# One more instruction in an inverse square root, and another order of two kinds of work on GpSimd, in an attention and expert kernel

## The chip, the cores and the metric

The kernel runs on one core of a Trainium2 chip. The core has five engines that run their own instruction streams and wait for each other on semaphores: TensorE (PE; its weight loads are listed as PEld), VectorE (DVE), ScalarE (ACT), GpSimd (POOL) and SyncE (SP, which here issues DMAs). The metric is the device time of one execution in microseconds (us); the time of a kernel is the median of its runs.

## The reference

For x of shape 16 x 128 x 128 (16 batches of 128 rows, 128 columns):

```python
xn = ln(x, g_norm)
q = (xn @ Wq)          # 16 heads of 64
k, v = split(xn @ Wkv) # one key and one value head, shared by all heads
k, v = concat(null_kv, k), concat(null_kv, v)          # 129 keys
q = l2norm(q) * q_scale;  k = l2norm(k) * k_scale
sim = einsum(q, k) * 8 + attn_bias                     # bias from a small MLP over positions
sim = where(causal or masked, -max, sim)
out = ln(concat_heads(softmax(sim) @ v) @ Wout, g_out)
# mixture of experts on `out`: one shared expert, and the best 2 of 7 routed ones
x = x + shared(out) + sum over 2 experts of weight * expert(out)
```

Each `l2norm` and `ln` needs 1 / sqrt of a sum of squares or of a variance per row.

## The kernel before

**Stages.** Up to about 46 us weights and inputs are loaded, x is normalised, keys and values are made for all batches, and the first experts' weights are turned and split. Then comes the attention loop over 16 batches, software-pipelined: `run_steps` calls each engine's `step(t, p, on)` for t = 0 to 18, and in step t an engine works on batches t, t-1, t-2 and t-3, at different points of their way. Behind it the rows are sorted by expert (12 batches first, then 4), sent with indirect DMAs on GpSimd to a buffer in HBM, and 54 tiles go through the experts, 16 of the shared one and 38 of routed ones.

**A batch in the loop.** The 16 heads are worked on in four groups of 4 (c = 0 to 3). TensorE makes the queries and the scores in PSUM. VectorE's `scores(c)` writes score * (1/norm of the query) + bias and mask into `Pb` (a part of `p_space`, L1012, four instructions of 128x129), then takes the row maximum (L1016). ScalarE takes the exponential and its row sum (L689). VectorE's `invert(c)` takes the reciprocal of the sums into `inv` (L1032). GpSimd's `norm_p(c)` multiplies the group by it (L504, one instruction of 128x516). TensorE turns the result (`turn_p(c)`) and multiplies with the values.

**GpSimd in the loop.** Besides `norm_p`, `add_mask(c)` adds the masks `madd` of a batch to the bias of four heads and writes it into `biasm` (a part of `biasm_space`, two batches deep; L495, 128x516). That is what `scores(c)` adds. In its step t GpSimd does `norm_p(2, 3)`, `add_mask(0, 1)`, `norm_p(3, 3)`, `add_mask(1, 1)`, `norm_p(0, 2)`, `add_mask(2, 1)`, `norm_p(1, 2)`, `add_mask(3, 1)`. The second number says how many batches back from t. By the waits, GpSimd's step t runs beside VectorE's step t-1. Below, N0 to N3 stand for the normalisation of a group, M0 to M3 for its mask addition.

**VectorE in the loop.** The order of a step is: `scores(0)`, reciprocal of group 3, `scores(1)`, keeping y, reciprocal of group 0, `scores(2)`, reciprocal of group 1, keeping the head outputs, `scores(3)`, `norms()`, reciprocal of group 2. `norms` takes the sums of squares of the next batch's queries from PSUM (a clamp, L1054) and calls `rsqrt` on 16 columns. Every instruction in it waits for the one ahead by a semaphore (`link`, counted by `CHAIN`). The next step's `scores(0)` needs the result `rn`.

**rsqrt.** The function makes a first guess from the bits of the number and refines it by three Newton steps of three instructions:

```python
own(nc.vector.tensor_scalar(y.bitcast(I32), v.bitcast(I32), -0.5, float(RSQRT_MAGIC), ALU.mult, ALU.add))
```

All its tensors are columns in SBUF. It is called in `layer_norm_small`, twice on 17 columns before the loop (statistics of x, norms of the keys), in `norms` for each of 16 batches, and in `root_y` twice: for batches 0 to 11 at the end of step 14, and for the last four behind the loop. The constants 1 and the magic number lie in `ints`, filled in both kernels.

Of the kernel before, what the change touches and what calls it, by code (L numbers as in the profile page):

```python
# [5 lines left out]
ALU = mybir.AluOpType  # L6
# [4 lines left out]
I32 = mybir.dt.int32  # L11
U32 = mybir.dt.uint32

P = 128
# [3 lines left out]
RSQRT_MAGIC = 0x5F3759DF  # L18


def need(eng, sem, value):

    if not isinstance(value, int) or value > 0:
        eng.wait_ge(sem, value)


def adaln_ffn_kernel(nc: bass.Bass, x, cond, mask, g_norm, wq, wkv, q_scale, k_scale, null_bias, w0, b0, g0,
# [19 lines left out]
    Y_FIRST = NB - 4  # L47
    PARTS = (range(0, Y_FIRST), range(Y_FIRST, NB))

    CHAIN = 10  # L50
    CONSTS = 25
    MLP0_DMAS, MLP_DMAS, ROW_DMAS, SCALE_DMAS, EXPERT_DMAS = 3, 5, 3, 5, 5

# [22 lines left out]
    with ctx:  # L76
        def sb(name, shape, dt=F32):
            return ctx.enter_context(nc.sbuf_tensor(name, shape, dt))
# [75 lines left out]
        ints = sb("ints", [P, 2, H], I32)  # L154
# [119 lines left out]
        def spread(ap, n):  # L274

            return ap.unsqueeze(2).to_broadcast([ap.shape[0], ap.shape[1], n])
# [138 lines left out]
        def _(pool):  # L415
# [72 lines left out]
            def step(t, p, on):  # L488

                def add_mask(c, back):  # L490
                    if on(back):
                        b = t - back
                        heads = slice(c * HC, (c + 1) * HC)
                        need(pool, biased, NCH * (b - 2) + c + 1)
                        nc.gpsimd.tensor_tensor(biasm[:, b % 2, heads, :], bias[:, heads, :],  # L495
                                                madd[:, b:b + 1, :].to_broadcast([P, HC, KEYS]), ALU.add).then_inc(biasm_first if c < 2 else biasm_made, 1)

                def norm_p(c, back):
                    if on(back):
                        b = t - back  # L500
                        pool.wait_ge(inv_made, NCH * b + c + 1)
                        heads = slice(c * HC, (c + 1) * HC)
                        v = Pb[:, b % 2, heads, :]
                        nc.gpsimd.tensor_tensor(v, v, spread(inv[:, b % 2, heads], KEYS), ALU.mult).then_inc(p_normed, 1)  # L504

                norm_p(2, 3)
                add_mask(0, 1)
                norm_p(3, 3)
                add_mask(1, 1)
                norm_p(0, 2)  # L510
                add_mask(2, 1)
                norm_p(1, 2)
                add_mask(3, 1)
                if t == 4:
                    pool.wait_ge(expert_turned, 3 * E)
                    nc.gpsimd.memset(ones[:, :], 1.0).then_inc(sort_consts, 1)
                    for k in range(len(PARTS)):
                        nc.gpsimd.memset(run_up[k][:, :, :, :], 0.0).then_inc(sort_consts, 1)
                    nc.gpsimd.memset(tiles_up[:, :, :], 0.0).then_inc(sort_consts, 1)
                    pool.wait_ge(sort_consts, 4)  # L520
                    nc.gpsimd.affine_select(out=before[:, :], in_=ones[:, :], compare_op=ALU.is_gt, fill=0.0, base=0,
                                            pattern=[[1, P]], channel_multiplier=-1).then_inc(sort_consts, 1)

            run_steps(pool, step)


# [273 lines left out]
        def _(dve):  # L800
            done = 0

            def own(ins):

                nonlocal done
                done += 1
                ins.then_inc(dve_step, 1)
                dve.wait_ge(dve_step, done)

            def rsqrt(y, v, tmp, own):  # L810

                own(nc.vector.tensor_scalar(y.bitcast(I32), v.bitcast(I32), -0.5, float(RSQRT_MAGIC), ALU.mult, ALU.add))
                for k in range(3):
                    own(nc.vector.scalar_tensor_tensor(tmp, y, 1.0, y, ALU.mult, ALU.mult))  # L814
                    own(nc.vector.scalar_tensor_tensor(tmp, tmp, -0.5, v, ALU.mult, ALU.mult))  # L815
                    last = nc.vector.scalar_tensor_tensor(y, tmp, 1.5, y, ALU.add, ALU.mult)
                    if k < 2:
                        own(last)
                return last

            def layer_norm_small(g):

                own(nc.vector.bn_stats(bst[:, :], hA[:, :]))
                own(nc.vector.bn_aggr(bmv[:, :], bst[:, :]))
                own(nc.vector.tensor_scalar(brs[:, 0:1], bmv[:, 1:2], EPS, None, ALU.add))
                own(rsqrt(brs[:, 1:2], brs[:, 0:1], brs[:, 2:3], own))
                own(nc.vector.tensor_scalar(hA[:, :], hA[:, :], bmv[:, 0:1], brs[:, 1:2], ALU.subtract, ALU.mult))
                nc.vector.tensor_tensor(hA[:, :], hA[:, :], mlp_r[:, g, :], ALU.mult).then_inc(mlp_normed, 1)
# [23 lines left out]
            nc.vector.tensor_scalar(vx[:, NB:NB + 1], bmv[:, 1:2], EPS, None, ALU.add)  # L852
            own(nc.vector.tensor_scalar(va, x_mv[:, :, 1], EPS, None, ALU.add))
            own(rsqrt(rx, vx, tx, own))
            nc.vector.scalar_tensor_tensor(ma, x_mv[:, :, 0], -1.0, ra, ALU.mult, ALU.mult).then_inc(x_stats, 1)
            for g in range(NB // 4):
# [8 lines left out]
            def sum_k(g):  # L865
# [15 lines left out]
            own(sum_k(3))  # L881
            own(nc.vector.tensor_scalar(vk, vk, NORM_GUARD_SQ, None, ALU.max))
            own(rsqrt(rk, vk, tk, own))
            nc.vector.tensor_tensor(kdup[:, NB, :, :], kraw[:, NB, :].unsqueeze(1).to_broadcast([P, 2, DH]),
                                    rk[:, NB:NB + 1].unsqueeze(2).to_broadcast([P, 2, DH]), ALU.mult)
# [106 lines left out]
            def step(t, p, on):  # L992
# [49 lines left out]
                def norms():  # L1042
                    if on(0):
                        links = 0

                        def link(ins):
                            nonlocal links
                            links += 1
                            ins.then_inc(rnorm_step, 1)
                            dve.wait_ge(rnorm_step, CHAIN * t + links)  # L1050

# [4 lines left out]
                        rsqrt(rn[:, p, :], norm_in[:, 0, 0:H], norm_in[:, 1, 0:H], link).then_inc(rnorm_made, 1)  # L1056
                        assert links == CHAIN

# [480 lines left out]
```

## Time and profile before

| | us |
|---|---|
| time, median of 3 runs (lowest, highest) | 420.33 (418.44, 420.71) |
| the profiled execution: its time | 420.71 |
| the profiled execution: its span, first to last instruction | 418.9 |
| TensorE busy | 344.7 (82%) |
| VectorE busy | 298.0 (71%) |
| ScalarE busy | 271.3 (65%) |
| GpSimd busy | 229.2 (55%) |
| mean granted TensorE clock | 0.928 of full speed |

A share of the span averages over stages with different limits; what a change in the attention loop is worth is read inside that loop. A row of the timeline gives the start of a piece, how long it took, its engine, line and operation, what it wrote and from what, the shapes, a count, and in brackets the idle time ahead of it and who ended that. Pieces of one kind in a row are merged, with a count.

### The profile page before, as it was taken

How to read it: one execution, taken by the hardware profiler on the slowest of the kernel's cores; microseconds unless marked ns; L12 is line 12 of the kernel's file. 1: busy time of each engine (PE TensorE's matmuls, PEld its weight loads, DVE VectorE, ACT ScalarE, POOL GpSimd, SP SyncE). 2: the span in 40 equal slices, each digit the busy share in tenths (PEclk: the TensorE clock that was granted, in tenths of full speed). 3: DMA queues.
4: the chain of work that ended last, by engine and by line, in shares of the span. 5: the costliest groups of instructions: out<-in, count | busy, mean ns of one | idle time of the engine just before them, and what ended most of it. 6: DMA issues, size and time to landing. Idle time of an engine off the chain costs nothing.

```text
span 418.9 us, 10175 instructions
## 1 busy us (share of the span) xinstructions
PE 344.7 (82%) x2921; PEld 297.2 (71%) x2922; DVE 298.0 (71%) x1139; ACT 271.3 (65%) x919; POOL 229.2 (55%) x255
## 2 busy tenths in 40 slices
PE   0286785899999999999996887697649999999990
PEld 0275564678887888878874674597549989999980
DVE  1849396899999999999999954657315555556645
ACT  1384684999999999999995851364314544444440
POOL 6034815688777777777776330577711444444420
PEclk9998985999999999999998987669959999999997
DMA  5827299990000000000000000011111221121118
GB/s 168 243 71 207 67 212 195 197 189 3 2 1 2 3 2 2 3 2 2 3 2 1 2 0 2 32 51 52 56 48 33 65 63 53 48 63 53 35 55 248
DMA packets 39479, 26.55 MB, mean 63 GB/s; under 512 B 4464, under 2 KB 37130, under 8 KB 39438
## 3 DMA queue, kind: packets, MB, share of 16 engines
q1 hardware_dynamic: 34256, 20.60, 22.4%
q0 software_dynamic: 2240, 4.23, 3.0%
q10 hardware_dynamic: 2942, 1.21, 1.1%
q8 instruction: 21, 0.34, 0.4%
q14 instruction: 20, 0.16, 0.1%
HBM read 12.89 MB, written 13.54 MB: 63 GB/s over the span
## 4 chain that ended last, share of the span: by engine, by line
PE 57%; DVE 20%; POOL 7%; issue 7%; DMA 4%; ACT 3%; SPq 0%; ACTq 0%; DVEq 0%; POOLq 0%
PE bank L1195 44%; PE bank L1192 13%; POOL sent_rows L539 7%; DVE p_space L1012 4%; DMA q_space<-in_L_cond_g_dram 1%; DVE low L1016 1%; DMA bias<-result_rows 1%; DVE biasm_space L1147 1%; DVE xn L932 1%; DVE norm_in L815 1%; DVE norm_in L814 1%; DVE GL L916 1%; DVE p_space L839 1%; ACT xn L612 1%; DVE stat L815 1%
## 5 line engine op out<-in xcount | busy, mean ns | idle before, releaser
L689 ACT ACTIVATE p_space<-p_space,low 128x129 f32<-128x129 f32 x256 | 99.8, 404 | 5.9 <-DVE low L1016 5.9
L504 POOL TENSOR_TENSOR p_space<-p_space,inv 128x516 f32<-128x516 f32 x64 | 67.0, 1047 | 60.0 <-DVE inv L1032 58.9
L495 POOL TENSOR_TENSOR biasm_space<-bias,madd 128x516 f32<-128x516 f32 x64 | 76.1, 1192 | 0.1
L1012 DVE SCALAR_TENSOR_TENSOR p_space<-bank,rn,biasm_space 128x129 f32<-128x129 f32 x256 | 71.5, 343 | 4.8 <-PE bank L1195 3.9
L545 POOL DMA_INDIRECT result_rows<-oT_space,dest_ring x38 | 37.6, 990 | 61.0 <-DVE dest_ring L1161 60.4
L769 ACT ACTIVATE biasm_space<-bank 128x384 f32<-128x384 f32 x54 | 26.5, 491 | 58.6 <-PE bank L1192 58.6
L689 ACT ACTIVATION_READ_ACCUMULATOR p_space<-p_space,low 128x1 f32 x256 | 51.7, 202 | 0.0
L1195 PE MATMUL bank<-DT,biasm_space 128*128 (+1 forms) x324 | 46.6, 281 | 1.2 <-ACT biasm_space L769 1.2
L1016 DVE TENSOR_REDUCE low<-p_space 128x4 f32<-128x516 f32 x64 | 44.2, 691 | 2.2
L1192 PE MATMUL bank<-ident,p_space 128*128 128x128 f32 (+1 forms) x272 | 43.0, 285 | 3.2 <-ACT pT L704 3.2
L1195 PEld LDWEIGHTS bank<-DT,biasm_space 128*128 128x128 f32 x324 | 43.7, 196 | 2.1 <-ACT biasm_space L769 1.6
L704 ACT ACTIVATE pT<-bank 128x512 f32<-128x512 f32 x64 | 37.9, 592 | 10.6 <-PE bank L1195 7.1
L1195 PE MATMUL bank<-GH,yh 128*128 (+1 forms) x108 | 41.1, 381 | 3.7 <-DVE yl L1132 3.7
L1195 PEld LDWEIGHTS bank<-KB,q_space 64*128 64x128 f32 x512 | 31.8, 189 | 16.1 <-issue 15.2
L1195 PE MATMUL bank<-KB,q_space 64*128 64x129 f32 x512 | 38.5, 288 | 3.7 <-DVE p_space L1012 3.7
L1195 PE MATMUL bank<-pT,V 128*64 128x256 f32 x256 | 40.3, 418 | 0.0
L1132 DVE TENSOR_TENSOR yl<-bank,yh 128x128 fp32r<-128x128 f32 x38 | 11.1, 292 | 37.6 <-ACT yh L780 37.5
L1192 PEld LDWEIGHTS bank<-ident,p_space 128*128 128x128 f32 (+1 forms) x272 | 30.5, 143 | 10.2 <-issue 5.7
L1195 PE MATMUL bank<-xnT,wq_sb 128*128 128x128 f32 x256 | 36.7, 289 | 1.2 <-ACT sq L680 1.2
L1192 PE MATMUL bank<-ident,biasm_space 128*128 128x128 f32 x179 | 31.5, 294 | 6.5 <-DVE biasm_space L889 3.7
L1195 PE MATMUL bank<-GL,yh 128*128 (+1 forms) x108 | 36.0, 334 | 0.0
L1195 PE MATMUL bank<-GH,yl 128*128 (+1 forms) x108 | 35.9, 332 | 0.0
(217 smaller groups left out, 708.4 us busy)
## 6 DMA issues: line engine op xcount, KB each, us to landing
sent_rows<-fill_row SPq DMA_DIRECT2D x2, 1950.0 KB, 24.5
sent_rows<-fill_row SPq DMA_DIRECT2D x2, 1885.0 KB, 20.3
q_space<-sent_rows SPq DMA_DIRECT2D x38, 65.0 KB
xs<-in_x_dram SPq DMA_DIRECT2D x4, 256.0 KB, 6.3
bias<-bias_rows SPq DMA_DIRECT2D x1, 1024.0 KB, 6.1
xn<-result_rows SPq DMA_DIRECT2D x4, 256.0 KB, 4.7
bias<-result_rows SPq DMA_DIRECT2D x4, 256.0 KB, 5.6
out_dram<-xs SPq DMA_DIRECT2D x4, 256.0 KB, 2.5
```

Source lines behind the costliest of these rows:

```text
L495: nc.gpsimd.tensor_tensor(biasm[:, b % 2, heads, :], bias[:, heads, :], madd[:, b:b + 1, :].to_broadcast([P, HC, KEYS]), ALU.add).then_inc ...
L504: nc.gpsimd.tensor_tensor(v, v, spread(inv[:, b % 2, heads], KEYS), ALU.mult).then_inc(p_normed, 1)
L539: nc.gpsimd.indirect_dma_start(out=sent_dram[:, :], out_offset=bass.IndirectOffsetOnAxis(ap=row_index[:, n, b:b + 1], axis=0), in_=send[k] ...
L545: nc.gpsimd.indirect_dma_start(out=result_dram[:, :], out_offset=bass.IndirectOffsetOnAxis(ap=dest_ring[:, m:m + 1], axis=0), in_=result[: ...
L689: last = nc.scalar.activation(v, v, ACT.Exp, bias=low[:, b % 2, h:h + 1], accum_out=den[:, b % 2, h:h + 1])
L704: nc.scalar.activation(pT[:, c % 2, :], bank[turned_bank(t, c)][:, :], ACT.Copy).then_inc(p_kept, 1)
L769: nc.scalar.activation(hT[:, (m - 3) % 2, :], bank[4 + (m - 3) % 2][0:IC, 0:ICH * P], ACT.Copy).then_inc(hT_kept, 1)
L1012: last = nc.vector.scalar_tensor_tensor(Pb[:, q, h, :], src, rn[:, q, h:h + 1], biasm[:, q, h, :], ALU.mult, ALU.add)
L1016: nc.vector.tensor_reduce(low[:, q, c * HC:(c + 1) * HC], Pb[:, q, c * HC:(c + 1) * HC, :], AX_X, ALU.max, negate=True).then_inc(maxed, 1)
L1132: nc.vector.tensor_tensor(yl[:, m % 2, :], src, yh[:, m % 2, :].bitcast(F32), ALU.subtract).then_inc(yl_made, 1)
L1192: return nc.tensor.transpose(out, in_, ident[0:n, 0:n])
L1195: return nc.tensor.matmul(out, a, b, start=start, stop=stop, skip_group_check=True)
```

## The change

Two things. In `rsqrt` the first guess takes two tensor-tensor instructions (a shift of the bits, and a subtraction from the magic number) in place of one tensor-scalar instruction, and the square in each Newton step is a tensor-tensor instruction instead of a scalar-tensor-tensor one. So each root has eleven instructions instead of ten. On GpSimd, M0, M1 and M2 are made for batch t instead of t-1, one step earlier, and the order within a step is N2, N3, N0, M0, N1, M3, M2, M1.

```diff
-    CHAIN = 10
+    CHAIN = 11
...
                 norm_p(2, 3)
-                add_mask(0, 1)
                 norm_p(3, 3)
-                add_mask(1, 1)
                 norm_p(0, 2)
-                add_mask(2, 1)
+                add_mask(0, 0)
                 norm_p(1, 2)
                 add_mask(3, 1)
+                add_mask(2, 0)
+                add_mask(1, 0)
...
             def rsqrt(y, v, tmp, own):
-                own(nc.vector.tensor_scalar(y.bitcast(I32), v.bitcast(I32), -0.5, float(RSQRT_MAGIC), ALU.mult, ALU.add))
+                n = v.shape[1]
+                own(nc.vector.tensor_tensor(tmp.bitcast(I32), v.bitcast(I32), ints[:, 0, 0:1].to_broadcast([P, n]),
+                                            ALU.logical_shift_right))
+                own(nc.vector.tensor_tensor(y.bitcast(I32), ints[:, 1, 0:1].to_broadcast([P, n]), tmp.bitcast(I32), ALU.subtract))
                 for k in range(3):
-                    own(nc.vector.scalar_tensor_tensor(tmp, y, 1.0, y, ALU.mult, ALU.mult))
+                    own(nc.vector.tensor_tensor(tmp, y, y, ALU.mult))
                     own(nc.vector.scalar_tensor_tensor(tmp, tmp, -0.5, v, ALU.mult, ALU.mult))
                     last = nc.vector.scalar_tensor_tensor(y, tmp, 1.5, y, ALU.add, ALU.mult)
```

GpSimd's instructions from the last split of an expert's weights (`GH`, `GL`) into the first steps of the loop, in the kernel before. `biasm_space<-bias,madd` is a mask addition, `p_space<-p_space,inv` a normalisation:

```order
L469 TENSOR_TENSOR GL<-biasm_space,GH 128x352
L495 TENSOR_TENSOR biasm_space<-bias,madd 128x516 x6
L504 TENSOR_TENSOR p_space<-p_space,inv 128x516
L495 TENSOR_TENSOR biasm_space<-bias,madd 128x516
L504 TENSOR_TENSOR p_space<-p_space,inv 128x516
L495 TENSOR_TENSOR biasm_space<-bias,madd 128x516
L504 TENSOR_TENSOR p_space<-p_space,inv 128x516
L495 TENSOR_TENSOR biasm_space<-bias,madd 128x516
```

The same place on GpSimd in the changed kernel:

```order
L469 TENSOR_TENSOR GL<-biasm_space,GH 128x352
L495 TENSOR_TENSOR biasm_space<-bias,madd 128x516 x7
L504 TENSOR_TENSOR p_space<-p_space,inv 128x516
L495 TENSOR_TENSOR biasm_space<-bias,madd 128x516
L504 TENSOR_TENSOR p_space<-p_space,inv 128x516
L495 TENSOR_TENSOR biasm_space<-bias,madd 128x516 x3
L504 TENSOR_TENSOR p_space<-p_space,inv 128x516 x3
L495 TENSOR_TENSOR biasm_space<-bias,madd 128x516
L504 TENSOR_TENSOR p_space<-p_space,inv 128x516
L495 TENSOR_TENSOR biasm_space<-bias,madd 128x516 x3
```

Where normalisations and mask additions took turns, three additions (M3, M2, M1) now stand in a row, and then three normalisations (N2, N3, N0); ahead of the first normalisation there are seven additions instead of six.

VectorE's root of the query norms in a step of the changed kernel, from the clamp (which stands at L1057 there) to the reciprocal behind it:

```order
L1057 TENSOR_SCALAR norm_in<-bank 128x16
L813 TENSOR_TENSOR norm_in<-norm_in,ints 128x16
L815 TENSOR_TENSOR rn<-ints,norm_in 128x16
L817 TENSOR_TENSOR norm_in<-rn 128x16
L818 SCALAR_TENSOR_TENSOR norm_in<-norm_in 128x16
L819 SCALAR_TENSOR_TENSOR rn<-norm_in,rn 128x16
```

The first two rows behind the clamp stand in the place of one row `L812 TENSOR_SCALAR`; the last three come three times in both kernels, the first of them as a scalar-tensor-tensor instruction (L814) before.

## Rows read from the trace of the kernel before

**Rows 1.** The chain that ended last, shares of the span by engine.

```profile
PE 57%; DVE 20%; POOL 7%; issue 7%; DMA 4%; ACT 3%; SPq 0%; ACTq 0%; DVEq 0%; POOLq 0%
```

**Rows 2.** Stretch: length, busy PE, PEld, DVE, ACT, POOL (instructions), clock, DMA.

```profile
84.75:206.79 122.04, 122.04 (x1278) 98.22 (x1278) 114.87 (x428) 120.09 (x474) 96.56 (x93) 1.00 0.09 16
```

**Rows 3.** Timeline of VectorE over step 4 of the loop.

```profile
96.08 1.13 DVE L1012 SCALAR_TENSOR_TENSOR p_space<-bank,rn,biasm_space 128x129 f32<-128x129 f32 x4
...
100.16 0.14 DVE L1032 RECIPROCAL inv<-den 128x4 f32<-128x4 f32 x1
100.34 1.13 DVE L1012 SCALAR_TENSOR_TENSOR p_space<-bank,rn,biasm_space 128x129 f32<-128x129 f32 x4
...
104.58 0.17 DVE L1054 TENSOR_SCALAR norm_in<-bank 128x16 f32<-128x16 f32 x1
104.78 0.17 DVE L812 TENSOR_SCALAR rn<-norm_in 128x16 int32<-128x16 int32 x1
...
106.66 0.18 DVE L816 SCALAR_TENSOR_TENSOR rn<-norm_in,rn 128x16 f32<-128x16 f32 x1
106.75 0.17 DVE L1032 RECIPROCAL inv<-den 128x4 f32<-128x4 f32 x1
106.94 1.13 DVE L1012 SCALAR_TENSOR_TENSOR p_space<-bank,rn,biasm_space 128x129 f32<-128x129 f32 x4
```

**Rows 4.** Timeline of GpSimd beside it.

```profile
100.46 1.04 POOL L504 TENSOR_TENSOR p_space<-p_space,inv 128x516 f32<-128x516 f32 x1
101.47 1.19 POOL L495 TENSOR_TENSOR biasm_space<-bias,madd 128x516 f32<-128x516 f32 x1
...
103.62 1.19 POOL L495 TENSOR_TENSOR biasm_space<-bias,madd 128x516 f32<-128x516 f32 x1
107.00 1.05 POOL L504 TENSOR_TENSOR p_space<-p_space,inv 128x516 f32<-128x516 f32 x1 [2.19 <-DVE inv L1032]
```

**Rows 5.** Timeline of GpSimd at the loop's start.

```profile
46.49 6.93 POOL L495 TENSOR_TENSOR biasm_space<-bias,madd 128x516 f32<-128x516 f32 x6
```

**Rows 6.** Timeline of VectorE beside it, root of step 0.

```profile
50.58 0.57 DVE L812 TENSOR_SCALAR rn<-norm_in 128x16 int32<-128x16 int32 x1
51.19 1.12 DVE L814 SCALAR_TENSOR_TENSOR norm_in<-rn 128x16 f32<-128x16 f32 x1
52.34 1.11 DVE L815 SCALAR_TENSOR_TENSOR norm_in<-norm_in 128x16 f32<-128x16 f32 x1
53.49 0.17 DVE L816 SCALAR_TENSOR_TENSOR rn<-norm_in,rn 128x16 f32<-128x16 f32 x1
```

**Rows 7.** Timeline of GpSimd and VectorE in step 1.

```profile
62.33 1.05 POOL L504 TENSOR_TENSOR p_space<-p_space,inv 128x516 f32<-128x516 f32 x1 [8.91 <-DVE inv L1032]
...
65.60 1.11 DVE L815 SCALAR_TENSOR_TENSOR norm_in<-norm_in 128x16 f32<-128x16 f32 x1
...
68.00 0.17 DVE L816 SCALAR_TENSOR_TENSOR rn<-norm_in,rn 128x16 f32<-128x16 f32 x1
```

**Rows 8.** Timeline of VectorE in step 2.

```profile
77.94 0.18 DVE L1032 RECIPROCAL inv<-den 128x4 f32<-128x4 f32 x1 [1.12 <-ACT p_space L689]
...
82.39 0.17 DVE L1054 TENSOR_SCALAR norm_in<-bank 128x16 f32<-128x16 f32 x1
```

**Rows 9.** Timeline of VectorE at the end of step 14, root of y.

```profile
217.71 0.17 DVE L1032 RECIPROCAL inv<-den 128x4 f32<-128x4 f32 x1
...
219.07 1.12 DVE L812 TENSOR_SCALAR stat<-stat 128x12 int32<-128x12 int32 x1
...
222.14 0.35 DVE L1012 SCALAR_TENSOR_TENSOR p_space<-bank,rn,biasm_space 128x129 f32<-128x129 f32 x1
```

**Rows 10.** The chain of work in order of time, root of the key norms.

```profile
33.51 0.81 DVE stat L815
```

**Rows 11.** Stretches, columns as in rows 2.

```profile
226.00:228.00 2.00, 2.00 (x21) 0.83 (x20) 1.97 (x9) 1.70 (x9) 1.97 (x3) 0.50 0.00 0
...
238.00:240.00 2.00, 1.43 (x13) 0.68 (x9) 1.97 (x10) 2.00 (x11) 1.05 (x1) 1.00 0.00 0
```

## The prediction

> **What bounds the kernel now.** I read the page first, then one stretch of the attention loop, then single instructions. By the chain that ended last, TensorE holds 57% of the span and VectorE 20% [rows 1]. The loop from the first score instruction of step 3 to that of step 14 (84.75 to 206.79 us) shows why: TensorE is busy 122.04 of 122.04 us, ScalarE 120.09, VectorE 114.87, GpSimd 96.56 [rows 2]. So a step lasts 122.04 / 11 = 11.10 us, TensorE sets it, and the reader should see that two other engines stand close behind. Step 4 on VectorE shows how close: it runs from 96.08 to 106.94, which is 10.86 us, and about 0.1 us of that is a wait in front of the third score group (100.16 to 100.34 instead of the 0.09 us from the reciprocal of 106.75 to what follows on a free engine) [rows 3]. VectorE's own work is thus 10.75 us, 0.35 under TensorE's.
>
> The step ends on VectorE with the inverse root (`norms`): a clamp at 104.58, then ten dependent instructions that start 0.21 us apart, the last at 106.66. GpSimd has nothing to do just then: its last mask addition starts at 103.62, its next instruction at 107.00 (idle 2.19 us, released by the reciprocal of 106.75) [rows 3, 4]. What happens when the two do meet stands in three other places. In step 0 GpSimd runs six mask additions without a gap from 46.49 to 53.42, 1.15 us apart [rows 5]. The first instruction of VectorE's chain takes 0.57 us in place of 0.17, the third 1.11, and the fourth, at 53.49, 0.17 again [rows 6]: each ends 0.03 us after a GpSimd addition ends, so one link passes per GpSimd instruction, and none is held when GpSimd is idle. In step 1 (65.60, 1.11 us) and in the root of y (219.07, 1.12 us) it is the same [rows 7, 9]. Score instructions (one input from PSUM), reductions and reciprocals keep their times beside busy GpSimd; only links of the root whose tensors all lie in SBUF are held.
>
> **The change, part by part.** *The root itself* gets one link more: eleven instead of ten behind the clamp, 0.21 us each [rows 3]. A tensor-tensor instruction on 16 columns isn't in the trace with both inputs in SBUF; nearest are the links at 0.17 us, and I take that. In the steady loop this alone is hidden: 10.75 + 0.21 = 10.96, below 11.10. Before the loop three roots stand on the chain (one link of theirs, 0.81 us, in [rows 10]), so + 0.6.
>
> *The order on GpSimd* decides. Call the start of the reciprocal of head group 0 (100.16) zero. GpSimd's normalisation of group 0 is released 0.25 later (as 106.75 to 107.00) [rows 3, 4]. From there a normalisation takes 1.01 to the next start and a mask addition 1.15 [rows 4, 5]. Before, two mask additions and one more normalisation followed and GpSimd was through at about 4.65. Now there come N0 at 0.25, M0 at 1.26, N1 at 2.41, M3 at 3.42, M2 at 4.57, M1 at 5.72, done at 6.91. VectorE asks for its first link at 104.78 - 100.16 = 4.62, less the 0.1 of waits that a late VectorE doesn't have: 4.5. It meets M3 (ends 4.61), is done at 4.63; the second link is held by M2 to 5.78, the third by M1 to 6.94; the other eight are free because GpSimd then waits for the reciprocal behind them. The eleventh starts at 6.97 + 7 x 0.21 = 8.44, and the next step's scores 0.28 later (106.66 to 106.94). With 4.08 us from the step's start to the reciprocal (96.08 to 100.16) a step lasts 4.08 + 8.44 + 0.28 = **12.80 us**, 1.70 more than TensorE's 11.10. VectorE becomes the bound. TensorE then idles once a step, where it waits for the normalised group 2 that GpSimd can start only behind the root.
>
> The sum, against the profiled execution (span 418.9, time 420.71, so 1.8 lie outside the span):
> - Steps 3 to 13: 11 x 1.70 = 18.7.
> - Step 0: seven masks instead of six run without a gap, to 54.6 [rows 5]. Four links are held in place of three; the eleventh starts at 54.67 + 6 x 0.21 = 55.93 against 54.75 for the tenth before (53.49 + 6 x 0.21) [rows 6]. 1.2. This chain and the next gate weight splits that TensorE waits for, so nothing covers it.
> - Step 1: N0 starts at 62.33 plus the 1.2; M0, N1, M3, M2, M1 follow and end at 70.2. Five links are held, the eleventh starts at 71.3 against 68.00 [rows 7], 3.3 later, of which 1.2 is old: 2.1.
> - Step 2: zero is 77.94, the clamp comes 4.45 later, the first link at 4.65, just behind M3's end: held by M2, the second by M1, then nine free. The next scores at 8.92 against 84.75 - 77.94 = 6.81 [rows 2, 8]: 2.1.
> - Step 14: 4.08 + 8.44 + 0.09, then the root of y. Before, two of its instructions were held, by N2 and by the mask behind it (219.07) [rows 9]; now only N2 runs there. From the reciprocal (217.71) to the next scores 3.75 in place of 4.43. The step takes 16.4 against 222.14 - 206.79 = 15.35 [rows 2, 9]: 1.0.
> - Step 15: no new masks for a batch 16, so N1 and M3 are done at 4.3 and nothing is held: 0.2 for the link.
> - Before the loop: 0.6. Behind it the order is the same; later roots lie beside GpSimd's DMA issues.
>
> Together 25.9: span 444.8, time 446.6 against 420.71, and some 446 against the median of 420.33, which is 0.4 lower.
>
> Unknown prices. (1) The first link meets M3's end with 0.1 us to spare; where it comes late it waits for M2 instead: 0.2 a step, up to + 2.3. (2) Five of the eleven links are now tensor-tensor. If these weren't held, M2 would hold the fourth link, M1 the fifth, the eleventh would start at 8.02, a step last 12.38, and steps 0 to 2 and 14 lose some 2 less: 440. (3) TensorE's clock. It was granted 0.50 from 226 to 228 us, behind two stalls, and 1.00 from 238 to 240 at 1.43 busy of 2.00 us [rows 11]. An idle stretch of 1.7 in 12.8 is nearer to the second; I take no loss.
>
> **Rivals.**
> *Tensor-tensor links pass.* Case (2): 440. For it, the trace holds only scalar-tensor-tensor and tensor-scalar links up; against it, they read the same tensors, and the square of `L814`, one tensor given twice, was held for 1.12 us in step 0 [rows 6]. The Trainium skill, SBUF — State Buffer, § Who interferes with whom, says that tensor_tensor with both inputs in SBUF contends with GpSimd's reads through the shared read interface; by that rule all eleven links can be held, which is the forecast; taken the other way the sum is the 440 above.
>
> *TensorE falls to the lower clock.* Two stretches of 2 us a step at 0.50 as in [rows 11] cost 2 us of its work, 0.3 more than it idles: 11 x 0.3 = 3.3 on top, 450; with (1) as well, 452.
>
> *VectorE wins the port (not slower).* Where a GpSimd addition ends and VectorE's link and M2 both stand ready, the link could get in and GpSimd wait out the whole root. It decides at one point, the end of M3. Then steps last 11.10 as now (10.96 of VectorE work, GpSimd with 2.2 us to spare), the root of y gains 0.7, the early roots cost 0.6 and 0.4: 421. If steps 0 and 1 were freed as well, whose links were held some 4 us, 417. Against it: in step 0 exactly this handover came three times, and GpSimd kept its pitch of 1.15 each time [rows 5, 6]. That page of the Trainium skill says that whoever issues first gets the shared pair for the whole instruction and the other fully blocks; by that rule a link that came first would win, but a link is issued only 0.03 us after its predecessor and M2 stands queued, so the trace and the rule agree on the forecast.
>
> **How the numbers follow.** Forecast 446 at 0.72 (with (1), 446 to 449); tensor-tensor links pass or some other half of the collision, 440, at 0.12; lower clock, 450 to 452, at 0.10; VectorE wins, 417 to 421, at 0.04; the change costs more by something not seen, 0.02. The range runs from 438, two under the second case, to 453, one over the third, and leaves out the last two. A measurement of this kernel tells some 0.5% (2 us) from no change. Faster 0.02, same 0.02, slower 0.96, as only the port rival ends inside or under that band.
>
> **What would show it.** Steps of 12.8 us between the first score instructions; in each, three links of 0.1, 1.1 and 1.1 us and eight of 0.17; GpSimd's idle time split into two short waits behind N2 and N3 and none, or little, before the root; TensorE with one stall of about 1.7 us, put down to GpSimd's normalisation. Step 1's root about 6 us long. Wrong would be: M2 and M1 longer than 1.2 (GpSimd held), tensor-tensor links at 0.17 beside busy GpSimd, or granted clock below 1.00 in steps 3 to 13.

## The result and the profile after

The changed kernel takes 447.23 us (median; 446.19 to 448.18) against 419.39 (418.44 to 420.71) before: ratio 1.0661, 95% interval 1.0616 to 1.0707. The profiled execution has a time of 446.81, a span of 445.0 and a mean granted clock of 0.929. Forecast were a time of 446.6 and a span of 444.8 for it, and some 446 for the median, with a range from 438 to 453.

The chain that ended last, shares of the span by engine (before: rows 1):

```profile
PE 39%; DVE 37%; issue 7%; POOL 7%; DMA 4%; ACT 3%; SPq 0%; DVEq 0%; ACTq 0%; POOLq 0%
```

TensorE has lost 18 points of the chain, and VectorE has gained 17. The same stretch as in [rows 2], from the first score instruction of step 3 to that of step 14, with the same columns:

```profile
92.58:233.17 140.59, 124.64 (x1276) 98.94 (x1276) 134.78 (x440) 123.63 (x473) 97.00 (x93) 1.00 0.03 6
```

A step lasts 140.59 / 11 = 12.78 us instead of 11.10. TensorE was busy without a gap and is now idle for 16 us; VectorE is busy 134.78, 19.9 more. Most of that is links of the root that are held, which means that they take 1.11 us instead of 0.17; the eleventh link has a small part in it (with ten links and the same order on GpSimd, below, VectorE is busy 132.63). The clock stays at 1.00. GpSimd does the same work in the same time (97.00 against 96.56).

VectorE at the end of a step, to be read beside [rows 3] (L1057 was L1054, L1015 was L1012, L1035 was L1032, and TensorE's L1198 was L1195):

```profile
220.41 1.13 DVE L1015 SCALAR_TENSOR_TENSOR p_space<-bank,rn,biasm_space 128x129 f32<-128x129 f32 x4
...
224.49 0.15 DVE L1035 RECIPROCAL inv<-den 128x4 f32<-128x4 f32 x1
...
228.72 0.16 DVE L1057 TENSOR_SCALAR norm_in<-bank 128x16 f32<-128x16 f32 x1
228.91 0.19 DVE L813 TENSOR_TENSOR norm_in<-norm_in,ints 128x16 int32<-128x16 int32 x1
229.14 1.11 DVE L815 TENSOR_TENSOR rn<-ints,norm_in 128x16 int32<-128x16 int32 x1
230.28 1.11 DVE L817 TENSOR_TENSOR norm_in<-rn 128x16 f32<-128x16 f32 x1
231.43 0.18 DVE L818 SCALAR_TENSOR_TENSOR norm_in<-norm_in 128x16 f32<-128x16 f32 x1
...
232.89 0.17 DVE L819 SCALAR_TENSOR_TENSOR rn<-norm_in,rn 128x16 f32<-128x16 f32 x1
...
233.17 1.13 DVE L1015 SCALAR_TENSOR_TENSOR p_space<-bank,rn,biasm_space 128x129 f32<-128x129 f32 x4
```

And GpSimd beside it, to be read beside [rows 4]:

```profile
222.43 1.05 POOL L504 TENSOR_TENSOR p_space<-p_space,inv 128x516 f32<-128x516 f32 x1 [0.91 <-DVE inv L1035]
224.72 1.05 POOL L504 TENSOR_TENSOR p_space<-p_space,inv 128x516 f32<-128x516 f32 x1 [1.24 <-DVE inv L1035]
225.72 1.19 POOL L495 TENSOR_TENSOR biasm_space<-bias,madd 128x516 f32<-128x516 f32 x1
226.87 1.04 POOL L504 TENSOR_TENSOR p_space<-p_space,inv 128x516 f32<-128x516 f32 x1
227.88 3.48 POOL L495 TENSOR_TENSOR biasm_space<-bias,madd 128x516 f32<-128x516 f32 x3
233.23 1.05 POOL L504 TENSOR_TENSOR p_space<-p_space,inv 128x516 f32<-128x516 f32 x1 [1.87 <-DVE inv L1035]
```

M3, M2 and M1 run from 227.88 to 231.36 without a pause. The first link slips by M3's end with 0.19; the second ends at 230.25, the third at 231.39, each beside one mask addition; the other eight take 0.17 to 0.18 and start 0.21 apart. GpSimd has now three waits a step (0.91, 1.24 and 1.87 us, all for a reciprocal) in the place of one of 2.19.

The waits in the stretch, with the engine, what waited for whom, us in total, times, and the longest. First the kernel before, where TensorE has none:

```profile
POOL p_space L504 <- DVE inv L1032: 24.5, 11, 2.3
```

Then the changed kernel:

```profile
POOL p_space L504 <- DVE inv L1035: 43.7, 33, 2.1
...
PE bank L1198 <- DVE rn L819: 16.0, 11, 1.6
```

TensorE stalls once a step, ahead of the matmuls with `wo_sb` (the projection of the heads), and is released by the last link of VectorE's root, not by a normalisation on GpSimd:

```profile
233.32 2.02 PE L1198 MATMUL bank<-wo_sb,oT_space 128*128 128x128 f32 x16 [1.42 <-DVE rn L819]
```

The early steps. GpSimd's first masks and VectorE's root of step 0, against [rows 5, 6]:

```profile
48.62 8.07 POOL L495 TENSOR_TENSOR biasm_space<-bias,madd 128x516 f32<-128x516 f32 x7
...
53.01 0.27 DVE L813 TENSOR_TENSOR norm_in<-norm_in,ints 128x16 int32<-128x16 int32 x1
...
55.61 1.11 DVE L818 SCALAR_TENSOR_TENSOR norm_in<-norm_in 128x16 f32<-128x16 f32 x1
56.76 0.17 DVE L819 SCALAR_TENSOR_TENSOR rn<-norm_in,rn 128x16 f32<-128x16 f32 x1
```

Step 1, against [rows 7]: the root runs from 67.26 to 73.32, 6.06 us, with five links held, by M0, N1, M3, M2 and M1 (the first of them, at 67.44, for 0.38).

```profile
67.26 0.14 DVE L1057 TENSOR_SCALAR norm_in<-bank 128x16 f32<-128x16 f32 x1
...
71.14 1.10 DVE L819 SCALAR_TENSOR_TENSOR rn<-norm_in,rn 128x16 f32<-128x16 f32 x1
72.28 0.17 DVE L817 TENSOR_TENSOR norm_in<-rn 128x16 f32<-128x16 f32 x1
```

Step 14, root of y, against [rows 9]: one instruction held in place of two.

```profile
246.00 1.05 DVE L930 TENSOR_SCALAR stat<-stat 128x12 f32<-128x12 f32 x1
247.09 0.17 DVE L813 TENSOR_TENSOR stat<-stat,ints 128x12 int32<-128x12 int32 x1
...
249.43 1.13 DVE L1015 SCALAR_TENSOR_TENSOR p_space<-bank,rn,biasm_space 128x129 f32<-128x129 f32 x4
```

### The profile page after: what moved, and what is told of

Its sections match the earlier page's. It is cut to its first block, busy times and chain, and to the rows that moved or that the text cites. A ratio compares the mean times of both kernels' runs of the same rounds, so it can differ in the third digit from the quotient of the medians.

```text
span 445.0 us, 10196 instructions
## 1 busy us (share of the span) xinstructions
PE 343.8 (77%) x2921; PEld 294.5 (66%) x2922; DVE 324.1 (73%) x1160; ACT 274.8 (62%) x919; POOL 229.9 (52%) x255
## 4 chain that ended last, share of the span: by engine, by line
PE 39%; DVE 37%; issue 7%; POOL 7%; DMA 4%; ACT 3%; SPq 0%; DVEq 0%; ACTq 0%; POOLq 0%
PE bank L1198 31%; PE bank L1195 8%; POOL sent_rows L539 7%; DVE p_space L1015 6%; DVE norm_in L817 5%; DVE rn L815 4%; DVE low L1019 3%; DVE norm_in L818 2%; DVE rn L819 2%; DVE oT_space L1027 2%; DMA q_space<-in_L_cond_g_dram 1%; DMA bias<-result_rows 1%; DVE norm_in L813 1%; DVE biasm_space L1150 1%; DVE xn L935 1%
## 5 line engine op out<-in xcount | busy, mean ns | idle before, releaser
L495 POOL TENSOR_TENSOR biasm_space<-bias,madd 128x516 f32<-128x516 f32 x64 | 74.7, 1191 | 0.1
L1015 DVE SCALAR_TENSOR_TENSOR p_space<-bank,rn,biasm_space 128x129 f32<-128x129 f32 x256 | 71.3, 341 | 4.4 <-PE bank L1198 4.1
L689 ACT ACTIVATION_READ_ACCUMULATOR p_space<-p_space,low 128x1 f32 x256 | 49.4, 193 | 0.0
L1198 PE MATMUL bank<-wo_sb,oT_space 128*128 128x128 f32 x256 | 34.0, 288 | 19.6 <-DVE rn L819 18.8
L1198 PE MATMUL bank<-DT,biasm_space 128*128 (+1 forms) x324 | 45.9, 278 | 1.2 <-ACT biasm_space L769 1.2
L1198 PEld LDWEIGHTS bank<-wo_sb,oT_space 128*128 128x128 f32 x256 | 31.4, 200 | 22.5 <-issue 22.5
L1195 PE MATMUL bank<-ident,p_space 128*128 128x128 f32 (+1 forms) x272 | 42.4, 282 | 3.2 <-ACT pT L704 2.0
L1198 PEld LDWEIGHTS bank<-DT,biasm_space 128*128 128x128 f32 x324 | 43.2, 194 | 2.0 <-ACT biasm_space L769 1.6
L1198 PE MATMUL bank<-GH,yh 128*128 (+1 forms) x108 | 40.8, 378 | 3.8 <-DVE yl L1135 3.8
L1198 PEld LDWEIGHTS bank<-KB,q_space 64*128 64x128 f32 x512 | 32.2, 191 | 16.0 <-issue 15.1
L1198 PE MATMUL bank<-KB,q_space 64*128 64x129 f32 x512 | 38.9, 290 | 3.8 <-DVE p_space L1015 3.8
L1198 PE MATMUL bank<-pT,V 128*64 128x256 f32 x256 | 39.7, 412 | 0.0
L1195 PEld LDWEIGHTS bank<-ident,p_space 128*128 128x128 f32 (+1 forms) x272 | 30.2, 142 | 10.0 <-POOL p_space L504 6.2
L1198 PE MATMUL bank<-xnT,wq_sb 128*128 128x128 f32 x256 | 35.8, 284 | 1.2 <-ACT sq L680 1.2
L1195 PE MATMUL bank<-ident,biasm_space 128*128 128x128 f32 x179 | 31.0, 291 | 6.7 <-DVE biasm_space L892 3.9
```

The lines of the kernel that those rows point to most:

```text
L689: last = nc.scalar.activation(v, v, ACT.Exp, bias=low[:, b % 2, h:h + 1], accum_out=den[:, b % 2, h:h + 1])
L1015: last = nc.vector.scalar_tensor_tensor(Pb[:, q, h, :], src, rn[:, q, h:h + 1], biasm[:, q, h, :], ALU.mult, ALU.add)
L1195: return nc.tensor.transpose(out, in_, ident[0:n, 0:n])
L1198: return nc.tensor.matmul(out, a, b, start=start, stop=stop, skip_group_check=True)
```

## The experiments

The theory: while GpSimd runs instructions that read SBUF, links of the root whose inputs all lie in SBUF are held, one link for each such instruction, and the new order leaves a row of them beside the root. Rivals: the root itself is dearer (its tensor-tensor form or its length); the masks are early and so something else is late; any busy GpSimd holds VectorE.

**The order alone.** The kernel before, with the new order on GpSimd and the old root.

```diff
                 norm_p(2, 3)
-                add_mask(0, 1)
                 norm_p(3, 3)
-                add_mask(1, 1)
                 norm_p(0, 2)
-                add_mask(2, 1)
+                add_mask(0, 0)
                 norm_p(1, 2)
                 add_mask(3, 1)
+                add_mask(2, 0)
+                add_mask(1, 0)
```

> The kernel before with the changed kernel's order on GpSimd and its own root (ten links). Theory, shared port: M3 holds the first link for an instant, M2 and M1 the second and third, seven are free; a step lasts 12.6 us (12.8 less one link of 0.21), the time is some 441 against 419.4, that is 21 to 22 us more. Rival, the new root's tensor-tensor instructions are what collides: then steps stay near 11.1 and the time within 2 us of before.

Measured 442.25 against 419.76, ratio 1.0529 (1.0482 to 1.0576), 22.5 us more and so half a microsecond above what was expected. The stretch of steps 3 to 13, then links of one root:

```profile
92.03:230.09 138.06, 124.63 (x1276) 98.93 (x1276) 132.63 (x428) 123.63 (x474) 97.00 (x93) 1.00 0.03 6
```

```profile
100.47 0.18 DVE L812 TENSOR_SCALAR rn<-norm_in 128x16 int32<-128x16 int32 x1
100.68 1.11 DVE L814 SCALAR_TENSOR_TENSOR norm_in<-rn 128x16 f32<-128x16 f32 x1
101.83 1.11 DVE L815 SCALAR_TENSOR_TENSOR norm_in<-norm_in 128x16 f32<-128x16 f32 x1
102.98 0.17 DVE L816 SCALAR_TENSOR_TENSOR rn<-norm_in,rn 128x16 f32<-128x16 f32 x1
```

The step is 138.06 / 11 = 12.55, 0.23 less than in the changed kernel, about one link of 0.21. The old scalar-tensor-tensor square (L814) is held for 1.11 us just as the tensor-tensor one is: for this link the form plays no part.

**The root alone.** The changed kernel with GpSimd's old order (the diff above, turned round).

> The changed kernel with GpSimd's order of before: only the root has one link more. Theory: in the steady loop the link fits under TensorE's 11.1 us (10.96 of VectorE work), outside it costs about 0.2 us in each of seven roots, so 420.5 to 421.5. Rival, the link is on the path in every step: 0.2 us in each of 11 steps more, 423 to 424.

Measured 422.21 (420.56 to 425.31) against 419.76, ratio 1.0068 (1.0038 to 1.0098), 2.5 us more and so above the 420.5 to 421.5 expected; the interval, 1.6 to 4.1 us more, just reaches into that. In the trace step 3 begins 1.2 us later than in the repeat of the kernel before that is shown below (87.49 against 86.31), step 16 1.6 later (237.53 against 235.94): where the rest, 0.9, comes from is not shown, and the two traced executions themselves lie only 0.8 apart (420.95 against 420.15). A step takes 11.09. The longer root is hidden where the root has GpSimd's pause to itself.

**Masks that only write.** In the changed kernel M1 and M2 are three `memset` each, so the masks and bias of those heads are left out of the scores.

```diff
-                        nc.gpsimd.tensor_tensor(biasm[:, b % 2, heads, :], bias[:, heads, :],
...
+                        if c in (1, 2):
+                            own(nc.gpsimd.memset(biasm[:, b % 2, heads, :], 0.0))
+                            own(nc.gpsimd.memset(biasm[:, b % 2, heads, :], 0.0))
+                            nc.gpsimd.memset(biasm[:, b % 2, heads, :], 0.0).then_inc(biasm_first if c < 2 else biasm_made, 1)
```

> The changed kernel with the mask additions of head groups 1 and 2 left out of the computation: in their places GpSimd writes the same 128x516 tile three times with zeros, with a semaphore wait between, so it is about as busy there but reads nothing from SBUF. Theory, GpSimd's reads are what holds VectorE's second input: links beside the zero writes take 0.17 us, steps about 11.1 us, time 420 to 425. Rival, any busy GpSimd holds the link: links of 0.4 to 1.1 us there, steps of 12 us or more, 438 or more.

Measured 421.77 in a single run, and steps of (208.18 - 85.67) / 11 = 11.14. GpSimd's first memset for each of the two masks, and links beside them:

```profile
105.66 0.53 POOL L496 MEMSET biasm_space<- 128x516 f32 x1
...
107.31 0.53 POOL L496 MEMSET biasm_space<- 128x516 f32 x1
...
105.91 0.17 DVE L818 TENSOR_TENSOR norm_in<-norm_in,ints 128x16 int32<-128x16 int32 x1
...
106.53 0.18 DVE L823 SCALAR_TENSOR_TENSOR norm_in<-norm_in 128x16 f32<-128x16 f32 x1
...
108.00 0.18 DVE L824 SCALAR_TENSOR_TENSOR rn<-norm_in,rn 128x16 f32<-128x16 f32 x1
```

GpSimd is busy from 105.66 to the next normalisation at 108.97, a microsecond longer than with two additions, and holds no link. So it isn't GpSimd's being busy that counts: what the memsets leave out is the reading of SBUF.

**One mask fewer in the row.** The changed kernel with the order N2, M0, N3, N0, M1, N1, M3, M2.

> The changed kernel with one of the three mask additions in a row taken out of the row: order N2, M0, N3, N0, M1, N1, M3, M2 (M0, M1 and M2 still a step early). Theory: GpSimd's chain from the reciprocal of group 0 ends with M2 at 5.76 instead of M1 at 6.91, so only one link after M3's is held, and a step lasts 4.08 + 7.49 + 0.28 = 11.85 us instead of 12.78; the time falls from 447 to some 434. Rival, what costs is that masks are made a step early: 447 as before.

Measured 434.45, ratio 1.035 (1.0283 to 1.0417); a step takes (221.74 - 91.46) / 11 = 11.84.

```profile
110.78 2.33 POOL L495 TENSOR_TENSOR biasm_space<-bias,madd 128x516 f32<-128x516 f32 x2
...
112.04 1.11 DVE L815 TENSOR_TENSOR rn<-ints,norm_in 128x16 int32<-128x16 int32 x1
113.19 0.17 DVE L817 TENSOR_TENSOR norm_in<-rn 128x16 f32<-128x16 f32 x1
```

There is one mask less beside the root and one held link less, and the step is 0.94 shorter. The price is counted in GpSimd instructions that overlap the chain.

**Early masks, in turns.** All masks at the changed kernel's batches, but N2, M0, N3, M3, N0, M2, N1, M1.

```diff
                 norm_p(2, 3)
+                add_mask(0, 0)
                 norm_p(3, 3)
+                add_mask(3, 1)
                 norm_p(0, 2)
-                add_mask(0, 0)
+                add_mask(2, 0)
                 norm_p(1, 2)
-                add_mask(3, 1)
-                add_mask(2, 0)
                 add_mask(1, 0)
```

> The changed kernel with all its masks a step early as in the change, but each behind a normalisation: N2, M0, N3, M3, N0, M2, N1, M1. Theory: GpSimd is idle beside the root again, steps are 11.1 us, the time is that of the new root alone, 421 to 423. Rival, masks a step early are the cost: some 447.

Measured 424.21 (422.15 to 425.13), ratio 1.0091 (1.0067 to 1.0116): one above the 421 to 423 expected. Steps take 11.10. The last mask of a step and the next normalisation:

```profile
118.28 1.19 POOL L495 TENSOR_TENSOR biasm_space<-bias,madd 128x516 f32<-128x516 f32 x1
121.76 1.05 POOL L504 TENSOR_TENSOR p_space<-p_space,inv 128x516 f32<-128x516 f32 x1 [2.29 <-DVE inv L1035]
```

GpSimd's pause is back. Making masks a step early costs nothing in the steady loop; the row of three at its end does. Step 3 begins 0.8 us later than with the root alone (88.33 against 87.49), from the seventh mask in step 0, but by step 16 the two are level (237.44 against 237.53). By these traces the 2.0 us between the two medians is not made in the loop; the two executions part behind it, where the work is the same (183.96 against 181.67 us from there to the end).

**The kernel before once more,** for the spread of places outside the loop.

> The kernel before once more, for its start. The changed kernel reached its first mask addition at 48.6 us against 46.5, and the kernel with the new order alone, whose program up to there is that of before, is also late by about 1.5. If the start differs from one execution to the next, this trace shows the first mask addition 1 us or more off 46.5; if not, it shows 46.5, and the changed kernels' starts have a cause of their own.

Measured 420.15 in a single run.

```profile
47.66 6.91 POOL L495 TENSOR_TENSOR biasm_space<-bias,madd 128x516 f32<-128x516 f32 x6
```

The first mask starts 1.2 us later than in [rows 5], with the same program. So 1 us before the loop is within the spread of a trace. Step 1 differs too: it takes 74.46 - 56.97 = 17.49 us here, against 17.08 in the first trace.

**A root with one operand in PSUM,** with the new order. y lies in a free corner of a PSUM bank, and each Newton step is turned so that every link reads one tensor from PSUM and one from SBUF; ten links.

```diff
+            def rsqrt_psum(out, v, tmp, own):
+                y = bank[7][:, 3 * P:3 * P + v.shape[1]]
+                own(nc.vector.tensor_scalar(y.bitcast(I32), v.bitcast(I32), -0.5, float(RSQRT_MAGIC), ALU.mult, ALU.add))
+                for k in range(3):
+                    own(nc.vector.scalar_tensor_tensor(tmp, y, 1.0, v, ALU.mult, ALU.mult))
+                    own(nc.vector.scalar_tensor_tensor(tmp, tmp, -0.5, y, ALU.mult, ALU.mult))
+                    last = nc.vector.scalar_tensor_tensor(y if k < 2 else out, tmp, 1.5, y, ALU.add, ALU.mult)
...
-                        rsqrt(rn[:, p, :], norm_in[:, 0, 0:H], norm_in[:, 1, 0:H], link).then_inc(rnorm_made, 1)
+                        rsqrt_psum(rn[:, p, :], norm_in[:, 0, 0:H], norm_in[:, 1, 0:H], link).then_inc(rnorm_made, 1)
```

> GpSimd's order of the change, but the root of the query norms keeps its intermediate y in PSUM, so that each link reads at most one tensor from SBUF; the same number of links (ten), the same semaphores. Theory, shared port: no link is held in the loop, all take 0.2 us or less, steps fall back to 11.1 us, and the held links of steps 0 and 1 vanish too: 415 to 420. Rival, the order itself delays something else (a mask or a normalisation that comes late): steps of 12.6 us and about 441, as with the order alone.

Measured 417.29 (415.75 to 418.36), ratio 0.9939 (0.9912 to 0.9966): 25 us less than the same order with the root in SBUF. The stretch of steps 3 to 13, three masks in a row on GpSimd, and three links beside them:

```profile
83.31:205.35 122.04, 122.04 (x1279) 98.27 (x1278) 114.61 (x428) 120.11 (x474) 96.88 (x94) 1.00 0.11 20
```

```profile
102.10 3.49 POOL L495 TENSOR_TENSOR biasm_space<-bias,madd 128x516 f32<-128x516 f32 x3
...
103.36 0.18 DVE L824 TENSOR_SCALAR bank<-norm_in 128x16 int32<-128x16 int32 x1
103.57 0.17 DVE L826 SCALAR_TENSOR_TENSOR norm_in<-bank,norm_in 128x16 f32<-128x16 f32 x1
...
105.23 0.17 DVE L828 SCALAR_TENSOR_TENSOR rn<-norm_in,bank 128x16 f32<-128x16 f32 x1
```

The same masks stand beside the whole root (102.10 to 105.59), and nothing is held. TensorE is again busy 122.04 of 122.04. The order, the number of links and their semaphores are kept; changed are the place of y and, with it, which factor a link takes first. This shows the cause, and the rival, a mask or normalisation that comes late by the order, is out.

**The same root in the kernel before.**

> The kernel before with the root of the query norms on y in PSUM, GpSimd's order as before. Theory: the three links held in step 0 and the three in step 1 (2.3 and 2.0 us) are free, and these roots lie on the path; the steady steps stay 11.1: 415 to 416 against 419.6. Rival, the order of masks is neutral only since nothing collides, and step 0 and 1 are bound by something else: no difference, 419 to 420.

Measured 417.25 (416.59 to 419.35) against 420.49, ratio 0.9925 (0.9897 to 0.9953). Step 3 begins at 83.29 against 86.31, so 3.0 us come from the roots of steps 0 and 1, 1.5 from each (the first scores of step 1 start at 55.45 against 56.97; step 2 takes 11.85 in both). That is about the measured 3.2. Expected were 415 to 416, from 2.3 and 2.0 us. The time is 0.8% below that of the kernel before, a small gain that its interval still tells from none.

**More roots of that kind:** the key norms' too, and M0 of the last batch behind N3 for the root of y.

> The same, and the root of the key norms on PSUM too, whose links GpSimd's weight splits hold for about 1.7 us in all, and the mask addition M0 of the last batch put behind N3, so that the root of y in step 14 is held once instead of twice (0.95 us). Theory: 2.5 us less than the kernel with the query roots alone, 412.5 to 414. Rival, TensorE or a load is late next there, and less than half of it arrives: 415.

Measured 417.09 (415.43 to 418.13), ratio 0.9912 (0.9883 to 0.9941): 3.1 or more above what was expected, and no different from the last; the rival, that less than half of it arrives, was nearer. The key root does shrink, from 3.83 us to 2.11, but the next instruction with two inputs in SBUF then meets GpSimd in its place. Here, then in the kernel without this edit, with TensorE's turning of the keys:

```profile
36.20 0.89 DVE L899 TENSOR_TENSOR biasm_space<-kraw,stat 128x128 f32<-128x128 f32 x1
37.84 3.86 PE L1207 MATMUL bank<-ident,biasm_space 128*128 128x128 f32 x17 [2.58 <-DVE biasm_space L904]
```

```profile
37.83 0.29 DVE L896 TENSOR_TENSOR biasm_space<-kraw,stat 128x128 f32<-128x128 f32 x1
38.87 3.86 PE L1204 MATMUL bank<-ident,biasm_space 128*128 128x128 f32 x17 [3.69 <-DVE biasm_space L901]
```

Of 1.7 us 1.0 reaches TensorE, 0.5 the first scores of step 1 (54.98 against 55.45) and 0.1 those of step 3. From 38 to 42 us TensorE runs at a granted clock of 0.50, the lower of its two levels, in both; from 42 to 46 it has 0.76 against 0.80. Whether that alone eats the rest was not tried. The root of y brings its 1.1 us by the sorting (243.05 against 244.16), and the medians don't show it.

## Why the prediction was right, and where it was not

The working by its terms, from the two profiled executions:

| term | forecast | measured |
|---|---|---|
| up to GpSimd's first mask | 0.6 | 2.13 (48.62 - 46.49) |
| step 0, first mask to first score of step 1 | 1.2 | 1.14 (10.47 against 9.33) |
| step 1 | 2.1 | 2.46 (19.54 against 17.08) |
| step 2 | 2.1 | 2.10 (13.95 against 11.85) |
| steps 3 to 13 | 18.7 | 18.55 (140.59 against 122.04) |
| step 14 | 1.0 | 0.91 (16.26 against 15.35) |
| step 15 | 0.2 | 0.20 (12.44 against 12.24) |
| behind the loop | 0 | -1.4 (from the router's turning: 171.9 against 173.3) |
| sum | 25.9 | 26.1 |

- **The step of 12.80** came out at 12.78, by the collision as forecast: a link of 0.19 at M3's end, two of 1.11, eight of 0.17. The mechanism is shown by four kernels: the hold goes when GpSimd only writes, shrinks by one hold when a mask leaves the row, goes when the pause is restored, and goes with one operand in PSUM.
- **TensorE's stall: this step missed.** The prediction had it wait for the normalisation of group 2. It waits 1.37 to 1.58 us for the last link of the root itself, ahead of the projection, whose matmuls write bank 7, where the sums of squares lie. `project()` waits for `rnorm_made`, which the last link sets, although only the clamp ahead of the links reads that bank; what an earlier release would bring was not tried. The size was near (1.7), the place and the releaser wrong. It cost nothing in the sum, as VectorE sets the step.
- **Up to the loop** the term was 0.6 and the two traces lie 2.13 apart. The roots' own part came as forecast: the three roots take 2.13 us instead of 1.93, 2.34 instead of 2.13, and 4.05 instead of 3.84 (the key norms), 0.62 together. Of the rest, 0.4 is there when VectorE starts at all (it waits for its first load until 8.52 instead of 8.13), and 0.8 arises around 30 us, where VectorE waits for TensorE and the repeat of the kernel before takes as long as the changed one. Over five kernels with the old root before the loop the first mask starts at 46.49 to 48.11 (mean 47.58), over five with the new at 47.14 to 48.62 (mean 48.28).
- **The total is closer than its parts by luck.** Behind the loop all kernels that compute the whole program have the same work, and it took 170.4 to 173.4 us; in the changed kernel TensorE is busy 135.9 us there for the same 957 matmuls, before 140.0, and why is open. The two strays, + 1.5 ahead of the loop and - 1.4 behind it, cancelled.
- **Step 1** took 0.4 more than forecast; its root took 2.06 more, as forecast, and the 0.4 lies behind it. It is spread and not the change: from the last link of that root to the next scores it is 4.90 us in the first trace of the kernel before, 5.33 in its repeat and 5.31 in the changed kernel.
- **Step 0** lost what it was to lose, though the root itself grew by 0.84, not 1.2: VectorE came to it 0.3 us later relative to the first mask (4.18 against 3.88), and the held links end with the masks in any case. The repeat of the kernel before shows the same: VectorE comes later there and only two links are held, and the step takes 9.31 against 9.33.
- **Tensor-tensor links pass (440)** fell: 1.11 us beside a mask addition, for L815 and L817. The Trainium skill, SBUF — State Buffer, § Who interferes with whom, says that VectorE instructions with two SBUF inputs contend with GpSimd instructions that read SBUF, and not with ones that only write it; 1.11 beside additions, and 0.17 beside memsets or with y in PSUM, agree.
- **The lower clock (450 to 452)** fell: the granted clock is 1.00 over the stretch, its upper level, with TensorE idle for 1.4 to 1.6 us a step.
- **VectorE wins the port (417 to 421)** fell: three masks took 3.48 us, 1.15 from one start to the next as before. The sentence of the Trainium skill that the prediction names there, on whoever issues first, stands under VectorE's two-port modes in that section; here no mask addition in any trace was longer than 1.22 us, beside held links or free ones.
- **GpSimd's waits.** The prediction named two short ones as a sign, behind N2 and N3, and they came (0.91 and 1.24 us). It left out the third, 1.87 us ahead of N2, which its own sum implies: GpSimd is through at 6.91 and the reciprocal of group 2 comes after the eleventh link at 8.44.
- **The root's own price** was put at 0.6 before the loop and nothing in steady steps. The kernel with the root alone gave 2.5 us, with 1.6 of it traced.

## What to carry to other kernels

A chain of short dependent VectorE instructions with two SBUF inputs passes one link per GpSimd instruction while GpSimd runs instructions that read SBUF without a pause, so look not at how long either engine is busy but at what stands beside the chain, and put GpSimd's pause there. Better still here was to keep one operand of each link in PSUM, after which the order on GpSimd no longer mattered (417.29 and 417.25 us with the new and the old order). Before you take out one such hold, look for the next instruction that it sheltered.

## What was not expected of the hardware

- A first guess that reads SBUF and writes PSUM, on 16 columns, took 0.18 us with GpSimd busy beside it (L824 above); the same instruction writing SBUF took 0.57 in step 0 [rows 6] and 1.12 on 12 columns in the root of y [rows 9]. Its one tensor input lies in SBUF in all three.
- GpSimd's work was not stretched: three masks took 3.48 us beside held links and 3.49 beside free ones, and no mask addition of any trace took less than 1.17 or more than 1.22.
- Two roots of ten links each, under the same order on GpSimd, differ by 25 us of 442 through the place of one tensor of 16 columns.
